# A recurrence in 256 steps: the order of two waits ahead of the same instruction, on ScalarE and VectorE

## The chip, the cores and the metric

The kernel runs on one core of a Trainium2 chip. The time is that of the device, in microseconds (us): 201.22 us before, the median of 3 runs (200.15 to 201.48).

## The reference

Two layers follow each other on x of 32 sequences, 256 steps, 256 features.

```python
# layer 0: the wavelet transform and its inverse, both scaled by one gate, come to x * gate
h = silu(cond @ W1.T + b1)
gate = sigmoid(h @ W2.T + b2)[:, None, :]
x = x + (v + a)                      # = x * (2 + gate)
# layer 1: a recurrence over the 256 steps
xW = einsum('ntd,dh->nth', x, Wx) + b
def step(prev_h, xw):
    next_h = tanh(prev_h @ Wh + xw)
    return next_h, next_h
x = x + swapaxes(h_t, 0, 1)          # h0 is cond
```

So there is a small gate product at the start, and then 256 steps, each of which needs the whole h of the step before it.

## The kernel before, in words

Features lie on the partitions, in two halves of 128 (`m` for the half that is written, `k` for the half that is read). Columns are steps times 32 sequences. All of x stays in SBUF as `x1`; it is scaled in place by the gate `g_t`, and once more into `x_ring`, which TensorE reads. h is written to `h_ring`, which has place for 4 steps. A turn is 4 steps (`TURN`), so there are 64 turns; `s` is a step's place in its turn.

- **TensorE** (PE; its weight loads are listed as PEld) runs a loop over turns. For each step it adds to PSUM the bias and x @ Wx ahead of time (`fill`), and then `recur`: Wh times h for `k = 0` once `h_ready[s][0]` is there, for `k = 1` once `h_ready[s][1]` is. The first half of a step's result lies in `bank_e`, the second in `bank_l`. The last product into each signals `z_whole[m]`. At `s = 0` there is nothing to fill. Every matmul is cut into four of 32 output columns; all have line L184.
- **ScalarE** (ACT) makes h: for each step `t` two ACTIVATE (tanh) of 128x32, L171, one from `bank_e` (`m = 0`) and one from `bank_l` (`m = 1`). Each waits for `z_whole[m]`. For even `t` from 4 on, that is 126 of the 256 steps, the first of them waits also for `out_ready`: VectorE's addition must have read what lies in the slot of `h_ring` that it writes, h of step `t - 4`.
- **VectorE** (DVE) runs, per turn, `scale` (L291) into `x_ring` and in place, and twice `add_out` (L303), which adds two steps of h to `x1` and signals `out_ready`. `add_out` waits for the last h that it reads (`h_ready[1][1]` or `h_ready[3][1]`) and for `x1_ready`, which is the in-place scale that it follows.
- **SyncE** (SP) loads x and stores finished columns of `x1` (L135), each store behind a count of `out_ready`. GpSimd clears one small tile at the start and then has nothing to do.

The engines' order is the order of the code. Of waits that stand ahead of one instruction in the code, the built program leaves the one that is written first on the instruction itself; each later one becomes a wait instruction of its own, ahead of the instruction. The lists of the order below name the waits as the engine comes to them: the last name in the brackets rides on the instruction that the row shows, those before it are instructions of their own. A row with one name has no wait instruction. The wait instructions take no place in the profile's busy time, and have no rows there.

Of the kernel before, what the change touches and what calls it, by code (L numbers as in the profile page):

```python
# [14 lines left out]
def build(nc, x, w1_cond, w2, wx, wh, b_rows, out):  # L15
# [8 lines left out]
    TURN, PART = 4, 2  # L24
    TURNS = T // TURN


    with ExitStack() as ctx:
# [3 lines left out]
        def sem(name):  # L32
            return ctx.enter_context(nc.semaphore(name))
# [39 lines left out]
        def high_half(tile):  # L73
            return tile.bitcast(BF16).rearrange("p (n two) -> p n two", two=2)[:, :, 1]


        def z_of(s, m, steps=1):
            part, of = divmod(s, PART)
            return bank_l[part][of][:, 0:B] if m else bank_e[part][:, of * B:(of + steps) * B]
# [11 lines left out]
        half_b_ready = sem("half_b_ready")  # L91
# [13 lines left out]
        h_ready = [[sem(f"h_ready_{s}{m}") for m in range(HALVES)] for s in range(TURN)]  # L105
        x1_ready = sem("x1_ready")
        out_ready = sem("out_ready")
# [34 lines left out]
        @block.scalar  # L142
        def _(act):
            act.dma_start(w1_t[:, 1, :], w1_cond[:, 1, :]).then_inc(w1_loaded[1], DMA)
            act.wait_ge(b_cleared, 1)
            act.dma_start(b_parts[32:97:32, :], b_rows).then_inc(b_loaded, DMA)


            act.wait_ge(ones_ready, 1)
            nc.scalar.activation(table_t[:], ones[:, 0:1], ACT.Tanh)  # L150
            for m in range(HALVES):
                act.wait_ge(z1_product, m + 1)
                if m == 0:
                    act.wait_ge(half_b_ready, 1)
                nc.scalar.activation(tanh_z[:, m, :], z_ps[0][m], ACT.Tanh, bias=half_b[:, m, 0:1],
                                     scale=0.5).then_inc(tanh_z1_ready, 1)
                nc.scalar.activation(z[:, m, :], z_ps[0][m], ACT.Identity, bias=w1_t[:, m, D + B:D + B + 1])\
                    .then_inc(z_ready, 1)
            for m in range(HALVES):
                act.wait_ge(z2_product, m + 1)  # L160
                nc.scalar.activation(tanh_z2[:, m, :], z_ps[1][m], ACT.Tanh, bias=half_b[:, m, 1:2],
                                     scale=0.25).then_inc(tanh_z2_ready, 1)

            for t in range(T):
                s = t % TURN
                for m in range(HALVES):
                    act.wait_ge(z_whole[m], t + 1)

                    if m == 0 and t >= TURN and t % 2 == 0:
                        act.wait_ge(out_ready, t // 2 - 1)  # L170
                    nc.scalar.activation(h_ring[:, m, s * B:(s + 1) * B], z_of(s, m), ACT.Tanh)\  # L171
                        .then_inc(h_ready[s][m], 1)

# [106 lines left out]
        @block.vector  # L280
        def _(dve):
            def steps_of(turn, part):
                first = (turn * TURN + part * PART) % CS * B
                return turn * TURN // CS, slice(first, first + PART * B)


            def scale(turn, part, in_place):
                c, cols = steps_of(turn, part)
                raw = x1[:, c, :, cols].rearrange("p k (s b) -> p k s b", b=B)
                ring = x_ring[:, :, part * PART * B:(part + 1) * PART * B].rearrange("p k (s b) -> p k s b", b=B)  # L290
                return nc.vector.tensor_tensor(raw if in_place else ring, raw,  # L291
                                               g_t[:].unsqueeze(2).to_broadcast([P, HALVES, PART, B]), ALU.mult)


            def scale_first(k):
                raw, ring = (a[:, k, 0:PART * B].rearrange("p (s b) -> p s b", b=B) for a in (x1[:, 0], x_ring))
                nc.vector.tensor_tensor(ring, raw, g_t[:, k, :].unsqueeze(1).to_broadcast([P, PART, B]), ALU.mult)\
                    .then_inc(first_input_ready, 1)

            def add_out(t, steps=2):  # L300
                c, cols = t // CS, slice(t % CS * B, (t % CS + steps) * B)
                s = t % TURN
                nc.vector.tensor_tensor(x1[:, c, :, cols], x1[:, c, :, cols], h_ring[:, :, s * B:(s + steps) * B],  # L303
                                        ALU.add).then_inc(out_ready, 1)

            nc.vector.memset(ones[:], 1.0).then_inc(ones_ready, 1)  # L306
            for k in range(HALVES):
                dve.wait_ge(w1_loaded[k], DMA)
            nc.vector.tensor_scalar(half_b[:], w1_t[:, :, D + B:], 0.5, None, ALU.mult)\  # L309
                .then_inc(half_b_ready, 1)  # L310
            for m in range(HALVES):
                dve.wait_ge(z_ready, m + 1)
                dve.wait_ge(tanh_z1_ready, m + 1)
                nc.vector.scalar_tensor_tensor(out=silu2[:, m, :], in0=tanh_z[:, m, :], scalar=1.0, in1=z[:, m, :],
                                               op0=ALU.add, op1=ALU.mult).then_inc(silu_ready, 1)
            dve.wait_ge(b_loaded, DMA)
            nc.vector.tensor_tensor(b_parts[64:97, :], b_parts[64:97, :], high_half(b_parts[64:97, :]), ALU.subtract)\
                .then_inc(b_ready, 1)
            dve.wait_ge(b_ready, 1)
            nc.vector.tensor_tensor(b_parts[96:97, :], b_parts[96:97, :], high_half(b_parts[96:97, :]), ALU.subtract)\  # L320
                .then_inc(b_ready, 1)

            dve.wait_ge(x_first_loaded, DMA)
            for m in range(HALVES):
                dve.wait_ge(tanh_z2_ready, m + 1)
                nc.vector.tensor_scalar(g_t[:, m, :], tanh_z2[:, m, :], 0.5, 2.5, ALU.mult, ALU.add)\
                    .then_inc(g_ready, 1)
                dve.wait_ge(g_ready, m + 1)
                scale_first(m)
            dve.wait_ge(x_loaded[0], DMA)  # L330
            scale(0, 1, in_place=False).then_inc(input_ready[1], 1)
            dve.wait_ge(first_input_ready, HALVES)
            scale(0, 0, in_place=True).then_inc(x1_ready, 1)
            dve.wait_ge(input_ready[1], 1)
            scale(0, 1, in_place=True).then_inc(x1_ready, 1)

            for turn in range(TURNS):
                t = turn * TURN
                more = turn + 1 < TURNS


                dve.wait_ge(h_ready[0 if turn else 1][1], turn + 1)
                if more:
                    if (t + TURN) % CS == 0:
                        dve.wait_ge(x_loaded[(t + TURN) // CS], DMA)
                    scale(turn + 1, 0, in_place=False).then_inc(input_ready[0], 1)
                else:
                    nc.vector.memset(x_ring[:, :, 0:PART * B], 0.0).then_inc(input_ready[0], 1)
                dve.wait_ge(h_ready[1][1], turn + 1)
                dve.wait_ge(x1_ready, 2 * turn + 1)  # L350
                add_out(t)
                if more:
                    dve.wait_ge(input_ready[0], turn + 1)
                    scale(turn + 1, 0, in_place=True).then_inc(x1_ready, 1)

                if more:
                    dve.wait_ge(h_ready[3][1], turn + 1)
                    dve.wait_ge(x1_ready, 2 * turn + 2)
                    add_out(t + 2)
                    scale(turn + 1, 1, in_place=False).then_inc(input_ready[1], 1)  # L360
                    dve.wait_ge(input_ready[1], turn + 2)
                    scale(turn + 1, 1, in_place=True).then_inc(x1_ready, 1)
                else:
                    dve.wait_ge(h_ready[2][1], TURNS)
                    dve.wait_ge(x1_ready, 2 * turn + 2)
                    add_out(t + 2, steps=1)
                    dve.wait_ge(h_ready[3][1], TURNS)
                    add_out(t + 3, steps=1)

# [33 lines left out]
```

## Time and profile before

| what | value |
|---|---|
| median of 3 runs | 201.22 us (200.15 to 201.48) |
| the profiled execution, its own time | 200.15 us |
| its span, first to last instruction | 198.4 us |
| PE, PEld busy | 178.2 us (90%), 166.3 us (84%) |
| DVE busy | 97.2 us (49%) |
| ACT busy | 77.1 us (39%) |
| granted TensorE clock, mean | 1.000 |

The profiled execution is one of the three runs, the fastest. Matmuls overlap each other, so 90% of PE's time is not work at its peak. The chain that ended last in the profile follows back from the last instruction to what released it.

### The profile page before, as it was taken

The numbers are of one execution on the slowest core, as the hardware profiler recorded it, in microseconds if no ns is written. First come the engines' busy times: TensorE is split into PE (matmuls) and PEld (weight loads), VectorE is DVE, ScalarE is ACT, GpSimd is POOL, SyncE is SP. The second block draws the span as 40 slices with busy tenths as digits, with TensorE's granted clock in tenths as the row PEclk, the third lists the DMA queues.
The fourth block names the chain that finished last, engine by engine and source line by source line (L and its number), as shares of the span: only waits on it lengthen the run. The fifth ranks groups of instructions, "written<-read, shape, count | busy, mean of one in ns | idle before, by whom it ended". The sixth has DMA issues, their size and how long they took to land.

```text
span 198.4 us, 33573 instructions
## 1 busy us (share of the span) xinstructions
PE 178.2 (90%) x16058; PEld 166.3 (84%) x16058; DVE 97.2 (49%) x395; ACT 77.1 (39%) x520; POOL 0.5 (0%) x5
## 2 busy tenths in 40 slices
PE   7679999999999999999999999999999999999995
PEld 4478898889888888988898888889888988888895
DVE  1424445554545455455545444554555454455543
ACT  4113344444433334444443333444444333344442
POOL 1000000000000000000000000000000000000000
DMA  6406999902002020200102020110202010020212
GB/s 150 178 7 209 406 416 406 360 4 106 0 19 88 0 107 0 106 0 36 69 2 106 0 107 0 52 54 2 106 0 106 0 73 35 0 107 0 106 53 53
DMA packets 6962, 17.99 MB, mean 91 GB/s; under 512 B 1699, under 2 KB 2726, under 8 KB 6950
## 3 DMA queue, kind: packets, MB, share of 16 engines
q1 hardware_dynamic: 6800, 17.71, 24.0%
q10 hardware_dynamic: 150, 0.15, 0.3%
q14 instruction: 9, 0.07, 0.1%
q8 instruction: 3, 0.05, 0.1%
HBM read 9.48 MB, written 8.39 MB: 90 GB/s over the span
## 4 chain that ended last, share of the span: by engine, by line
PE 86%; ACT 7%; issue 3%; DMA 2%; SPq 1%
PE bank_e L184 48%; PE bank_l L184 38%; ACT h_ring L171 7%; DMA wh_sb<-in_wh 2%; SPq L124 0%; SPq L123 0%; SPq L122 0%; SPq L121 0%
## 5 line engine op out<-in xcount | busy, mean ns | idle before, releaser
L184 PE MATMUL bank_e<-h_ring,wh_sb 128*32 128x32 f32 x4096 | 103.8, 201 | 14.7 <-ACT h_ring L171 14.0
L184 PE MATMUL bank_l<-h_ring,wh_sb 128*32 128x32 f32 x4096 | 100.0, 197 | 0.0
L184 PEld LDWEIGHTS bank_e<-h_ring,wh_sb 128*32 128x32 f32 x4096 | 76.5, 110 | 24.4 <-ACT h_ring L171 21.8
L171 ACT ACTIVATE h_ring<-bank_e 128x32 f32<-128x32 f32 x256 | 50.5, 197 | 115.6 <-PE bank_e L184 115.6
L303 DVE TENSOR_TENSOR x<-x,h_ring 128x128 f32<-128x128 f32 x129 | 37.5, 291 | 88.9 <-ACT h_ring L171 88.9
L184 PE MATMUL bank_l<-x_ring,wx_sb 128*32 128x32 f32 x4128 | 79.8, 200 | 0.0
L184 PEld LDWEIGHTS bank_l<-h_ring,wh_sb 128*32 128x32 f32 x4096 | 78.0, 112 | 0.0
L184 PE MATMUL bank_e<-x_ring,wx_sb 128*32 128x64 f32 x2064 | 74.3, 229 | 0.0
L184 PEld LDWEIGHTS bank_l<-x_ring,wx_sb 128*32 128x32 f32 x4128 | 62.1, 111 | 0.0
L184 PE MATMUL bank_l<-ones,b_parts 128*32 128x32 bf16 x1032 | 54.2, 181 | 0.0
L171 ACT ACTIVATE h_ring<-bank_l 128x32 f32<-128x32 f32 x256 | 50.3, 196 | 0.0
L184 PEld LDWEIGHTS bank_e<-x_ring,wx_sb 128*32 128x32 f32 x2064 | 45.2, 110 | 1.3 <-issue 1.3
L184 PEld LDWEIGHTS bank_l<-ones,b_parts 128*32 128x32 bf16 x1032 | 38.6, 98 | 0.0
L291 DVE TENSOR_TENSOR x<-x,g_t 128x128 f32<-128x128 f32 x128 | 36.8, 288 | 2.2
L291 DVE TENSOR_TENSOR x_ring<-x,g_t 128x128 f32<-128x128 f32 x127 | 36.1, 284 | 3.4 <-ACT h_ring L171 1.8
L184 PE MATMUL bank_e<-ones,b_parts 128*32 128x64 bf16 x516 | 30.2, 196 | 1.1 <-issue 1.1
L184 PEld LDWEIGHTS bank_e<-ones,b_parts 128*32 128x32 bf16 x516 | 17.9, 98 | 0.0
L178 PE MATMUL bank_e<-ones 128*128 128x256 bf16 x10 | 2.3, 419 | 1.1 <-DVE ones L306 1.1
L178 PEld LDWEIGHTS bank_e<-ones 128*128 128x128 bf16 x10 | 1.3, 143 | 1.5 <-DVE ones L306 1.0
L150 ACT ACT_TABLE_LOAD x1 | 1.3, 1283 | 2.5 <-issue 2.5
L184 PEld LDWEIGHTS bank_e<-w_t,wh_sb 128*32 128x32 f32 x16 | 0.3, 150 | 1.5 <-DMA wh_sb<-in_wh 1.5
L309 DVE TENSOR_SCALAR half_b<-w_t 128x4 f32<-128x4 f32 x1 | 0.2, 171 | 2.9 <-DMA w_t<-in_w_cond 2.9
(25 smaller groups left out, 10.8 us busy)
## 6 DMA issues: line engine op xcount, KB each, us to landing
x<-in_x SPq DMA_DIRECT2D x15, 512.0 KB, 9.3
out_dram<-x SPq DMA_DIRECT2D x15, 512.0 KB, 3.5
x<-in_x SPq DMA_DIRECT2D x1, 448.0 KB, 5.3
w_t<-in_w SPq DMA_DIRECT2D x1, 256.0 KB, 3.2
wx_sb<-in_wx SPq DMA_DIRECT2D x1, 256.0 KB, 4.6
wh_sb<-in_wh SPq DMA_DIRECT2D x1, 256.0 KB, 4.6
out_dram<-x SPq DMA_DIRECT2D x1, 256.0 KB, 2.4
w_t<-in_w_cond SPq DMA_DIRECT2D x1, 145.0 KB, 2.8
```

The source lines that it names most:

```text
L150: nc.scalar.activation(table_t[:], ones[:, 0:1], ACT.Tanh)
L171: nc.scalar.activation(h_ring[:, m, s * B:(s + 1) * B], z_of(s, m), ACT.Tanh)\
L178: nc.tensor.matmul(idle_ps, ones[:], ones[:, 0:1].to_broadcast([P, 256]), start=True, stop=True)
L184: done = nc.tensor.matmul(out[q:q + 32], weights[:, q:q + 32], moving, start=start, stop=stop, skip_group_check=True)
L291: return nc.vector.tensor_tensor(raw if in_place else ring, raw, g_t[:].unsqueeze(2).to_broadcast([P, HALVES, PART, B]), ALU.mult)
L303: nc.vector.tensor_tensor(x1[:, c, :, cols], x1[:, c, :, cols], h_ring[:, :, s * B:(s + steps) * B], ALU.add).then_inc(out_ready, 1)
L309: nc.vector.tensor_scalar(half_b[:], w1_t[:, :, D + B:], 0.5, None, ALU.mult)\
```

## The change

Waits ahead of the same instruction change their order in the code, and one is added. No computing instruction, DMA or tile changes.

```diff
             nc.scalar.activation(table_t[:], ones[:, 0:1], ACT.Tanh)
+            act.wait_ge(half_b_ready, 1)
             for m in range(HALVES):
                 act.wait_ge(z1_product, m + 1)
-                if m == 0:
-                    act.wait_ge(half_b_ready, 1)
                 nc.scalar.activation(tanh_z[:, m, :], z_ps[0][m], ACT.Tanh, bias=half_b[:, m, 0:1],
                                      scale=0.5).then_inc(tanh_z1_ready, 1)
...
             for t in range(T):
                 s = t % TURN
+
+                if t >= TURN and t % 2 == 0:
+                    act.wait_ge(out_ready, t // 2 - 1)
                 for m in range(HALVES):
                     act.wait_ge(z_whole[m], t + 1)
-
-                    if m == 0 and t >= TURN and t % 2 == 0:
-                        act.wait_ge(out_ready, t // 2 - 1)
                     nc.scalar.activation(h_ring[:, m, s * B:(s + 1) * B], z_of(s, m), ACT.Tanh)\
                         .then_inc(h_ready[s][m], 1)
...
+                dve.wait_ge(x1_ready, 2 * turn + 1)
                 dve.wait_ge(h_ready[1][1], turn + 1)
-                dve.wait_ge(x1_ready, 2 * turn + 1)
                 add_out(t)
                 if more:
                     dve.wait_ge(input_ready[0], turn + 1)
                     scale(turn + 1, 0, in_place=True).then_inc(x1_ready, 1)
+                dve.wait_ge(x1_ready, 2 * turn + 2)
 
                 if more:
                     dve.wait_ge(h_ready[3][1], turn + 1)
-                    dve.wait_ge(x1_ready, 2 * turn + 2)
                     add_out(t + 2)
...
                 else:
                     dve.wait_ge(h_ready[2][1], TURNS)
-                    dve.wait_ge(x1_ready, 2 * turn + 2)
                     add_out(t + 2, steps=1)
+                    dve.wait_ge(h_ready[3][0], TURNS)
                     dve.wait_ge(h_ready[3][1], TURNS)
                     add_out(t + 3, steps=1)
```

ScalarE's list of steps 3 to 6, before (`bank_e` rows are `m = 0`):

```order
L171 ACTIVATE h_ring<-bank_e 128x32 [waits z_whole_0]
L171 ACTIVATE h_ring<-bank_l 128x32 [waits z_whole_1]
L171 ACTIVATE h_ring<-bank_e 128x32 [waits out_ready,z_whole_0]
L171 ACTIVATE h_ring<-bank_l 128x32 [waits z_whole_1]
L171 ACTIVATE h_ring<-bank_e 128x32 [waits z_whole_0]
L171 ACTIVATE h_ring<-bank_l 128x32 [waits z_whole_1]
L171 ACTIVATE h_ring<-bank_e 128x32 [waits out_ready,z_whole_0]
L171 ACTIVATE h_ring<-bank_l 128x32 [waits z_whole_1]
```

The same steps, changed:

```order
L170 ACTIVATE h_ring<-bank_e 128x32 [waits z_whole_0]
L170 ACTIVATE h_ring<-bank_l 128x32 [waits z_whole_1]
L170 ACTIVATE h_ring<-bank_e 128x32 [waits z_whole_0,out_ready]
L170 ACTIVATE h_ring<-bank_l 128x32 [waits z_whole_1]
L170 ACTIVATE h_ring<-bank_e 128x32 [waits z_whole_0]
L170 ACTIVATE h_ring<-bank_l 128x32 [waits z_whole_1]
L170 ACTIVATE h_ring<-bank_e 128x32 [waits z_whole_0,out_ready]
L170 ACTIVATE h_ring<-bank_l 128x32 [waits z_whole_1]
```

At each even step `z_whole_0` and `out_ready` have changed places: `z_whole_0` is now the wait instruction of its own, and `out_ready` rides on the ACTIVATE.

VectorE's list of the last turn, before (`h_ready_31` is `h_ready[3][1]`):

```order
L348 MEMSET x_ring 128x2x64 [waits h_ready_01]
L303 TENSOR_TENSOR x<-x,h_ring 128x2x64 [waits x1_ready,h_ready_11]
L303 TENSOR_TENSOR x<-x,h_ring 128x2x32 [waits x1_ready,h_ready_21]
L303 TENSOR_TENSOR x<-x,h_ring 128x2x32 [waits h_ready_31]
L28 UNCONDITIONAL_BRANCH
```

The same place, changed:

```order
L347 MEMSET x_ring 128x2x64 [waits h_ready_01]
L302 TENSOR_TENSOR x<-x,h_ring 128x2x64 [waits h_ready_11,x1_ready]
L302 TENSOR_TENSOR x<-x,h_ring 128x2x32 [waits h_ready_21,x1_ready]
L302 TENSOR_TENSOR x<-x,h_ring 128x2x32 [waits h_ready_31,h_ready_30]
L28 UNCONDITIONAL_BRANCH
```

Every `add_out` now has its `h_ready` in a wait instruction of its own; the last one, which had one wait, has two.

## Rows read from the trace of the kernel before

**Rows 1.** The page's fourth part: shares of the chain that ended last.

```profile
PE 86%; ACT 7%; issue 3%; DMA 2%; SPq 1%
```

**Rows 2.** Timeline of ACT, steps 122 to 126: start, length, what.

```profile
100.24 0.20 ACT L171 ACTIVATE h_ring<-bank_e 128x32 f32<-128x32 f32 x1 [0.43 <-PE bank_e L184]
100.33 0.20 ACT L171 ACTIVATE h_ring<-bank_l 128x32 f32<-128x32 f32 x1
100.96 0.20 ACT L171 ACTIVATE h_ring<-bank_e 128x32 f32<-128x32 f32 x1 [0.43 <-PE bank_e L184]
101.05 0.20 ACT L171 ACTIVATE h_ring<-bank_l 128x32 f32<-128x32 f32 x1
101.68 0.20 ACT L171 ACTIVATE h_ring<-bank_e 128x32 f32<-128x32 f32 x1 [0.43 <-PE bank_e L184]
102.39 0.20 ACT L171 ACTIVATE h_ring<-bank_e 128x32 f32<-128x32 f32 x1 [0.43 <-PE bank_e L184]
103.11 0.20 ACT L171 ACTIVATE h_ring<-bank_e 128x32 f32<-128x32 f32 x1 [0.43 <-PE bank_e L184]
```

**Rows 3.** Timeline of PEld, the same steps: first weight loads of `recur`, and one fill.

```profile
100.49 0.16 PEld L184 LDWEIGHTS bank_e<-h_ring,wh_sb 128*32 128x32 f32 x8
...
100.61 0.16 PEld L184 LDWEIGHTS bank_e<-h_ring,wh_sb 128*32 128x32 f32 x8
...
101.20 0.11 PEld L184 LDWEIGHTS bank_e<-h_ring,wh_sb 128*32 128x32 f32 x1
...
101.92 0.16 PEld L184 LDWEIGHTS bank_e<-h_ring,wh_sb 128*32 128x32 f32 x8 [0.33 <-ACT h_ring L171]
...
102.17 0.14 PEld L184 LDWEIGHTS bank_e<-ones,b_parts 128*32 128x32 bf16 x4
...
102.64 0.16 PEld L184 LDWEIGHTS bank_e<-h_ring,wh_sb 128*32 128x32 f32 x8
```

**Rows 4.** Busy time by stretch; last columns are granted clock, DMA share, GB/s.

```profile
0.00:15.00 15.00, 10.56 (x434) 8.28 (x434) 4.43 (x19) 4.08 (x16) 0.52 (x5) 1.00 0.37 111
...
60.00:195.00 135.00, 124.58 (x11662) 117.47 (x11654) 69.36 (x282) 54.47 (x376) 0.00 (x0) 1.00 0.13 48
```

**Rows 5.** Timeline of the start: DVE, PEld and ACT around the gate product.

```profile
3.79 0.20 ACT L150 ACTIVATE table_t<-ones 128x1 f32<-128x1 bf16 x1
...
4.19 0.29 ACT L155 ACTIVATE tanh_z<-gate_bank,half_b 128x32 f32<-128x32 f32 x1 [0.20 <-PE gate_bank L184]
...
3.85 0.17 DVE L309 TENSOR_SCALAR half_b<-w_t 128x4 f32<-128x4 f32 x1 [2.85 <-DMA w_t<-in_w_cond]
4.69 0.19 DVE L314 SCALAR_TENSOR_TENSOR silu<-tanh_z,z 128x32 f32<-128x32 f32 x1 [0.67 <-ACT z L157]
...
5.00 0.60 PEld L184 LDWEIGHTS bank_l<-silu,w_t 128*32 128x32 f32 x32 [0.72 <-DMA w_t<-in_w]
```

**Rows 6.** ScalarE's load of half of W1: its issue, and from issue to landing.

```profile
0.73 0.42 ACTq L144 DMA_DIRECT2D w_t<-in_w_cond  x1
...
w_t<-in_w_cond ACTq DMA_DIRECT2D x1, 145.0 KB, 3.0
```

**Rows 7.** The start of the chain that ended last: start, length, what.

```profile
2.79 4.60 DMA wh_sb<-in_wh
7.43 0.45 PE bank_e L184 x16
```

**Rows 8.** Timeline of DVE: the end of the gate, then one turn in steady work.

```profile
6.74 0.23 DVE L297 TENSOR_TENSOR x_ring<-x,g_t 128x64 f32<-128x64 f32 x1
...
101.28 0.29 DVE L303 TENSOR_TENSOR x<-x,h_ring 128x128 f32<-128x128 f32 x1 [0.95 <-ACT h_ring L171]
101.49 0.28 DVE L291 TENSOR_TENSOR x_ring<-x,g_t 128x128 f32<-128x128 f32 x1
```

**Rows 9.** Timeline of the end: the last addition and the last store.

```profile
196.15 0.23 DVE L303 TENSOR_TENSOR x<-x,h_ring 128x64 f32<-128x64 f32 x1 [0.49 <-ACT h_ring L171]
...
196.41 0.37 SPq L135 DMA_DIRECT2D out_dram<-x  x1
```

## The prediction

> **What bounds the kernel now.** I read the page's chain first: 86% of it lies on PE and 7% on ACT [rows 1]. That says that the recurrence is the bound, not which of the two engines could be late without harm. For that I read the timelines of one turn in the middle. The reader is to see three things in them.
>
> First, the steps are even. The tanh of the first half starts at 100.24, 100.96, 101.68, 102.39 and 103.11, that is every 0.72 us [rows 2]; over 135 us there are 376 ACTIVATE, 188 steps, so 0.718 us each [rows 4]. By the spacing, 100.24 is step 122, and 101.68 and 103.11 are even steps too.
>
> Second, TensorE stands waiting for this tanh at every step, or is ready for it on the dot. The tanh at 100.24 ends at 100.44, and the first weight load of the next `recur` starts at 100.49; at 100.96 it is 101.16 to 101.20, at 101.68 101.88 to 101.92, at 102.39 102.59 to 102.64 [rows 2, 3]. The gap is 0.04 to 0.05 us in all four places of a turn, with much filled before (three of them) or nothing (the one with 0.33 us of idle). So no place in the turn has slack between the end of the first tanh and the products that need it. The path of a step is: tanh of the first half 0.20, the release of PE 0.05, then 0.47 until the products of both halves of h have released the next tanh.
>
> Third, the second half's tanh is not quite on that path. It ends at 100.33 + 0.20 = 100.53, a release of 0.05 makes 100.58, and the weight load that needs it starts at 100.61 [rows 2, 3], behind the products of `k = 0`, which are still being issued. It has some 0.03 us of slack, and if both tanh move together nothing is lost there.
>
> **The change part by part.** No work is added or removed. What moves is which of two waits rides on the instruction and which is an instruction of its own ahead of it.
>
> *ScalarE, 126 even steps.* Before, the wait instruction is for `out_ready`, which is satisfied long before; it is passed while the engine would idle anyway (0.43 us ahead of each first tanh [rows 2]), and the tanh itself then stands armed for `z_whole_0`. That this costs nothing can be read: even steps, with two waits, and odd steps, with one, are spaced by the same 0.72 [rows 2]. Changed, the engine stands in the wait instruction until `z_whole_0` arrives, and must then pass it, take up the ACTIVATE, and check `out_ready`, which has been there for long. Everything after the arrival is new time on the path. How much?
>
> The trace of before has two places in which the late wait is the one in an instruction of its own. On PE, the first product with silu waits in one instruction for silu and then carries the wait for w2. The silu instruction ends at 4.69 + 0.19 = 4.88, the weight load starts at 5.00 [rows 5], a gap of 0.12; with the wait on the instruction PE's gap is 0.05 [rows 2, 3]. The price is 0.07. On DVE, `half_b` waits in one instruction for ScalarE's half of W1 and carries the wait for the other half. That load is issued at 0.73 and takes 3.0, so it lands at about 3.73 [rows 6]; `half_b` starts at 3.85 [rows 5], a gap of 0.12. With the wait on the instruction DVE starts 0.03 after its releaser (the tanh at 101.05 ends at 101.25, the addition starts at 101.28 [rows 2, 8]). The price is 0.09. ScalarE itself shows only an upper bound: `half_b` ends at 3.85 + 0.17 = 4.02, and the ScalarE instruction that has its wait ahead starts at 4.19 [rows 5], 0.17 later, some of which goes to the product that it also needs; less 0.02 for a plain release, at most 0.15. The lower bound is 0, if the hardware passed a satisfied second wait for nothing; a gain is excluded here, since the even steps today show no cost that could go. I take 0.07. It is PE's price, from a pair released by an engine whose end is in the trace, while DVE's rests on a landing time read to 0.1 us.
>
> 126 x 0.07 = 8.8 us, all on the path, since the gaps of [rows 2, 3] have no slack at either place of an even step. The second tanh follows the first by 0.09 today [rows 2] and can follow it as closely when both are late; even if it doesn't move, it is not what is late.
>
> The Trainium skill (Advanced Engine Details and Errata, Clock Domains) has VectorE's sequencer at 0.96 GHz and those of TensorE and ScalarE at 1.2 GHz. If the price is sequencer time, DVE's 0.09 would be 0.07 on ScalarE, an estimate by that page, and 126 steps 9.1 us, where DVE's price as its row has it would make 11.3.
>
> *VectorE, each `add_out`.* It starts some 0.09 later, by DVE's own row. Who waits? The scale into `x_ring` behind it runs from 101.49 to 101.77, and PE's fill that needs it starts at 102.17 [rows 8, 3]: 0.40 of cover, so nothing. `out_ready` of the addition of steps 122 and 123, at 101.28 to 101.57, is wanted by the tanh of step 126, at 103.11 [rows 2]: 1.5 of cover. Stores other than the last are 0.09 later with nobody behind. Cost 0, and 0.09 per turn (5.8 us in 64) if that cover were gone.
>
> *VectorE, the last addition.* It has now two waits, the late one on its own: + 0.07. The last store starts at 196.41, right when the addition that starts at 196.15 has ended [rows 9], so this is on the path: + 0.1 us.
>
> *ScalarE, the gate.* `z1_product` is now the wait instruction of its own: the first gate tanh starts 0.07 later. The gate ends with the scale at 6.74 to 6.97 [rows 8]; PE waits for the load of Wh until 7.43 [rows 7] and runs Wh and bias first. Cover 0.4 us at least, cost 0.
>
> Sum: 8.8 + 0.1 = 8.9 us. The profiled execution took 200.15 us, its span 198.4, so 1.75 lies around it; changed, span 207.3 and time 209.0. The median of before, 201.22, is 1.07 above this execution, so against it the forecast is 210.1 us.
>
> **The rivals.**
>
> *A. Nothing changes.* Two satisfied checks in either order may take the same time, if ScalarE could take up the next instruction while it stands in the wait. For: the instruction counts on ScalarE are equal, and ScalarE is 39% busy. Against: the two places above, on the two other engines, show 0.07 and 0.09. Time 201.2. The Trainium skill (Perfetto Trace Analysis, Per-engine timelines) draws an ACT instruction's wait in a queue that the sequencer fills ahead, and the wait of a sequencer-only instruction in the sequencer itself. By that page this rival falls and the forecast stands; the two rows agree.
>
> *B. Faster.* If the hardware, against the list of the order, held back on the wait written last, then before would pay at each even step and the change would take that away: 126 x 0.07, 8.8 us less, 192.4. It decides if an even step is longer than an odd one today by 0.07. Rows 2 say 0.72 for both. That leaves it very little.
>
> *C. Only half of the steps pay.* In a turn PE idles visibly at one place only (0.33 at `s = 0`, [rows 3]); at the others the fill ends about when the tanh comes. If at `s = 2` the fill ended later than the tanh and hid the delay, 63 steps would pay: 4.4 us, 205.7. Against: the same gap of 0.04 to 0.05 at all four places.
>
> *D. ScalarE's price is larger*, between 0.10 and its bound of 0.15: 12.6 to 18.9 us, 213.9 to 220.2. For: ScalarE has no row of its own that is tight. Against: both other engines are at 0.09 or under.
>
> *E. The clock falls.* PE idles more: 0.07 in every second step, 5% of the time. The granted clock is 1.00 even in the first 15 us, where PE is busy 10.56 of 15, 70% [rows 4]; in the changed steps it stays near 88%. Were it to fall from 2.4 to 1.2 GHz for good, the 0.47 of products per step would at most double: up to 120 us more in 256 steps, 321.
>
> **How the numbers follow.** Forecast, with a price of 0.045 to 0.10 on ScalarE: 0.78. A 0.06, B 0.02, C 0.05, D 0.08, E 0.01. The price's ends give 201.22 + 5.7 + 0.1 = 207.0 and 201.22 + 12.6 + 0.1 = 213.9. With the spread of the runs (200.15 to 201.48) at the lower end, and since the most part of the chance lies at the middle, the range is 206.4 to 213.6, and leaves A, B, C, E and most of D out. Runs here lie within 0.7% of each other, so 1% (2 us) is what tells a change from none. Faster 0.02 (B), within 1% 0.06 (A), slower 0.92.
>
> **What would show it.** In the timeline of ACT, the first tanh would start at distances of 0.79 (to an even step) and 0.72 (to an odd one) in turn, and the idle ahead of it would be 0.50 and 0.43. The gap between the tanh's end and PE's weight load would stay 0.04 to 0.05, and PE's idle ahead of `recur` would grow from 0.33 to 0.40 where it is read at an even step. ACT's and PE's instruction lengths and the clock stay. VectorE's additions would start 0.10 behind the tanh that releases them instead of 0.03, and nobody would wait for them. Equal steps of 0.72 would mean A, unequal with the excess only at one of two even places C. I am wrong too if the excess lies between the tanh and PE rather than ahead of the tanh.

## The result and the profile after

The changed kernel takes 207.75 us (median of 4 runs, 206.93 to 208.17), beside 200.69 us of the kernel before (4 runs, 198.98 to 201.48): 1.036 times as long, 95% interval 1.028 to 1.044. That is 7.1 us more. The forecast was 8.9 more, 210.1 us, range 206.4 to 213.6.

The profiled execution took 206.96 us, its span is 205.1. ScalarE's timeline of one turn and a half in the middle answers to [rows 2] (start, length, what, idle ahead):

```profile
100.43 0.20 ACT L170 ACTIVATE h_ring<-bank_e 128x32 f32<-128x32 f32 x1 [0.43 <-PE bank_e L183]
100.52 0.20 ACT L170 ACTIVATE h_ring<-bank_l 128x32 f32<-128x32 f32 x1
101.21 0.20 ACT L170 ACTIVATE h_ring<-bank_e 128x32 f32<-128x32 f32 x1 [0.49 <-PE bank_e L183]
101.30 0.19 ACT L170 ACTIVATE h_ring<-bank_l 128x32 f32<-128x32 f32 x1
101.93 0.20 ACT L170 ACTIVATE h_ring<-bank_e 128x32 f32<-128x32 f32 x1 [0.43 <-PE bank_e L183]
...
102.71 0.20 ACT L170 ACTIVATE h_ring<-bank_e 128x32 f32<-128x32 f32 x1 [0.49 <-PE bank_e L183]
```

To an even step it is now 0.78 (100.43 to 101.21, 101.93 to 102.71), to an odd one 0.72 as before (101.21 to 101.93). The idle ahead of the first tanh is 0.49 and 0.43 in turn, where it was 0.43 throughout. So the price of an even step is 0.06 us, and it lies ahead of the tanh. The chain of work that ended last shows it from inside, at the even step of 101.21 (start, length, what):

```profile
101.11 0.02 PE bank_e L183
101.13 0.02 issue
101.15 0.02 ACTq L169
101.16 0.04 issue
101.21 0.21 ACT h_ring L170
101.42 0.04 issue
101.46 0.25 PE bank_e L183 x5
```

ACTq L169 is the wait instruction itself: 0.02 after the products' end it is passed, it takes 0.02, and 0.04 later the tanh starts. In the kernel before, the chain has nothing between the products' end and the tanh but the first of these pieces:

```profile
101.65 0.02 issue
101.68 0.21 ACT h_ring L171
```

So the arrival itself is noticed as fast as before, and the 0.06 is the wait instruction, 0.02, and the 0.04 until the tanh starts. How much of these 0.04 is taking up the tanh and how much the look at its own satisfied wait is not separated by any run.

The gap behind the tanh is 0.04 as before, and PE's timeline agrees: its first weight load comes at 101.46, after 0.39 of idle, where [rows 3] had 0.33.

```profile
101.46 0.16 PEld L183 LDWEIGHTS bank_e<-h_ring,wh_sb 128*32 128x32 f32 x8 [0.39 <-ACT h_ring L170]
```

Over a long stretch, the row that answers to [rows 4] has 360 ACTIVATE in 135 us, 180 steps of 0.75, the mean of 0.72 and 0.78; the granted clock is 1.00 as before.

```profile
60.00:195.00 135.00, 122.12 (x11170) 112.54 (x11164) 66.66 (x270) 51.80 (x360) 0.00 (x0) 1.00 0.12 47
```

Two things were not forecast. Two steps, 20 and 174, are stretched by 0.22 and 0.28 over their like. Around step 20 the timeline of ACT has

```profile
26.12 0.20 ACT L170 ACTIVATE h_ring<-bank_e 128x32 f32<-128x32 f32 x1 [0.49 <-PE bank_e L183]
26.47 0.20 ACT L170 ACTIVATE h_ring<-bank_l 128x32 f32<-128x32 f32 x1 [0.16 <-issue]
27.05 0.20 ACT L170 ACTIVATE h_ring<-bank_e 128x32 f32<-128x32 f32 x1 [0.39 <-PE bank_e L183]
```

where the second tanh stands 0.35 behind the first instead of 0.09, with nothing to wait for: the release column says issue. And the start, which here means all that lies ahead of step 12, took less time in this execution. Step 12 starts at 20.12,

```profile
20.12 0.20 ACT L170 ACTIVATE h_ring<-bank_e 128x32 f32<-128x32 f32 x1 [0.49 <-PE bank_e L183]
```

and in the kernel before at 21.18:

```profile
21.18 0.20 ACT L171 ACTIVATE h_ring<-bank_e 128x32 f32<-128x32 f32 x1 [0.43 <-PE bank_e L184]
```

The two spans can then be added up. Before step 12 the changed one is 1.06 ahead. Behind step 12 there are 121 even steps, 121 x 0.06 = 7.3, with the two long ones 7.8; the last addition brings 0.07. That is 7.8 + 0.07 - 1.06 = 6.8; the spans of 205.1 and 198.4 are 6.7 apart as rounded. The stalls and the shorter start, neither of them forecast, pull in opposite directions and in part hide each other.

At the end, the last addition starts 0.10 behind the tanh that releases it, where it was 0.03 in [rows 9]; the last store follows at 203.19.

```profile
202.63 0.20 ACT L170 ACTIVATE h_ring<-bank_l 128x32 f32<-128x32 f32 x1
```

```profile
202.93 0.23 DVE L302 TENSOR_TENSOR x<-x,h_ring 128x64 f32<-128x64 f32 x1 [0.50 <-ACT h_ring L170]
```

### The profile page after: what moved, and what is told of

Same layout as the page of the kernel before. It is cut to its first block, busy times and chain, and to the rows that moved or that the text cites. A ratio compares the mean times of both kernels' runs of the same rounds, so it can differ in the third digit from the quotient of the medians.

```text
span 205.1 us, 33574 instructions
## 1 busy us (share of the span) xinstructions
PE 181.2 (88%) x16058; PEld 165.3 (81%) x16058; DVE 97.3 (47%) x395; ACT 76.7 (37%) x520; POOL 0.5 (0%) x5
## 4 chain that ended last, share of the span: by engine, by line
PE 84%; ACT 6%; issue 4%; DMA 2%; SPq 1%; ACTq 1%
PE bank_e L183 48%; PE bank_l L183 36%; ACT h_ring L170 6%; DMA wh_sb<-in_wh 2%; ACTq L169 1%; SPq L124 0%; SPq L123 0%; SPq L122 0%; SPq L121 0%
## 5 line engine op out<-in xcount | busy, mean ns | idle before, releaser
L170 ACT ACTIVATE h_ring<-bank_l 128x32 f32<-128x32 f32 x256 | 49.8, 194 | 0.2 <-issue 0.2
(25 smaller groups left out, 10.8 us busy)
```

## The experiments

Below, a wait is called late where the wait that arrives last stands in an instruction of its own. The theory: a late wait costs, because the instruction behind it must be taken up after the arrival; the price is paid once per such arrival on the path of the recurrence, and by nothing else in the change. The rivals: that VectorE's part carries some of it; that it hangs on the even steps' place or on a fill; that wait instructions cost wherever they stand. Rows with the same figure under "before" ran on the same chip and share the runs of before.

| kernel | us, median | before | ratio (95%) | over before |
|---|---|---|---|---|
| ScalarE's part alone | 207.43 | 200.46 | 1.036 (1.027 to 1.044) | 7.0 |
| VectorE's part alone | 200.05 | 200.46 | 0.997 (0.993 to 1.001) | -0.4 |
| all steps late | 217.15 | 200.46 | 1.081 (1.073 to 1.090) | 16.7 |
| two early waits | 200.39 | 200.46 | 1.001 (0.996 to 1.006) | -0.1 |
| second half late | 205.38 | 199.48 | 1.027 (1.021 to 1.034) | 5.9 |
| one place late | 203.52 | 199.48 | 1.022 (1.015 to 1.028) | 4.0 |
| two behind the late one | 210.27 | 199.48 | 1.055 (1.048 to 1.062) | 10.8 |
| TensorE late | 221.01 | 199.48 | 1.108 (1.102 to 1.114) | 21.5 |
| three more ahead | 208.16 (1 run) | 200.45 | | 7.7 |
| warm start | 200.60 | 200.45 | 1.002 (0.998 to 1.005) | 0.2 |

### ScalarE's part alone

```diff
                 s = t % TURN
+                if t >= TURN and t % 2 == 0:
+                    act.wait_ge(out_ready, t // 2 - 1)
                 for m in range(HALVES):
                     act.wait_ge(z_whole[m], t + 1)
-                    if m == 0 and t >= TURN and t % 2 == 0:
-                        act.wait_ge(out_ready, t // 2 - 1)
```

> Only ScalarE's recurrence has the changed order (126 even steps, z_whole_0 in the wait instruction, out_ready on the tanh); VectorE and the gate are as before. If the whole price is the late wait on ScalarE: even steps 0.06 longer, 7.6 us, and some single stalls of 0.25 as seen at two steps, so 7 to 8 us over before, no different from the whole change. If VectorE's part carried some of the loss (additions 0.07 later, 128 of them), this kernel would be clearly faster than the whole change, by up to 4 to 9 us.

7.0 us over before, the same ratio as the whole change. Its steps are 0.78 and 0.72, and the long ones are again 20 and 174. The whole loss is in these lines.

### VectorE's part alone

```diff
-                dve.wait_ge(h_ready[1][1], turn + 1)
                 dve.wait_ge(x1_ready, 2 * turn + 1)
+                dve.wait_ge(h_ready[1][1], turn + 1)
                 add_out(t)
...
+                dve.wait_ge(x1_ready, 2 * turn + 2)
                 if more:
                     dve.wait_ge(h_ready[3][1], turn + 1)
-                    dve.wait_ge(x1_ready, 2 * turn + 2)
...
-                    dve.wait_ge(x1_ready, 2 * turn + 2)
                     add_out(t + 2, steps=1)
+                    dve.wait_ge(h_ready[3][0], TURNS)
                     dve.wait_ge(h_ready[3][1], TURNS)
```

> Only VectorE has the changed order; ScalarE is as before. If nobody waits for the additions: all steps 0.72, the last store 0.07 later, the time that of before within its spread. If the additions are on a path: 0.07 per turn or more, 4.5 us or more over before. The additions should start 0.09 behind the release instead of 0.02 in either case.

No difference. The price is there and covered: in its timelines the tanh of 100.25 ends at 100.45 and the addition starts at 100.54, 0.09 behind it where it was 0.03, and ScalarE's steps stay at 0.72. Over all additions of this kernel the median gap is 0.102 where it was 0.032: VectorE's price is 0.07.

```profile
100.25 0.20 ACT L171 ACTIVATE h_ring<-bank_l 128x32 f32<-128x32 f32 x1
100.87 0.20 ACT L171 ACTIVATE h_ring<-bank_e 128x32 f32<-128x32 f32 x1 [0.43 <-PE bank_e L184]
...
101.59 0.20 ACT L171 ACTIVATE h_ring<-bank_e 128x32 f32<-128x32 f32 x1 [0.43 <-PE bank_e L184]
```

```profile
100.54 0.29 DVE L303 TENSOR_TENSOR x<-x,h_ring 128x128 f32<-128x128 f32 x1 [0.41 <-ACT h_ring L171]
```

### All steps late

```diff
+                if t >= TURN:
+                    act.wait_ge(out_ready, t // 2 - 1)
                 for m in range(HALVES):
                     act.wait_ge(z_whole[m], t + 1)
-                    if m == 0 and t >= TURN and t % 2 == 0:
-                        act.wait_ge(out_ready, t // 2 - 1)
```

> All 252 steps from step 4 on wait for z_whole_0 in a wait instruction and carry out_ready (which odd steps did not have before; it is satisfied long before). If a late arrival in a wait instruction costs 0.06 each time: every step 0.78, 15.1 us over before. If the price hung on something of the even steps (their place in the turn, VectorE's work beside them): odd steps stay 0.72, 7.6 us over before.

16.7 us over before. Every step is 0.78 with 0.49 of idle ahead, odd ones too (100.29 and 101.84 are of one parity, 101.06 of the other):

```profile
100.29 0.20 ACT L170 ACTIVATE h_ring<-bank_e 128x32 f32<-128x32 f32 x1 [0.49 <-PE bank_e L183]
...
101.06 0.20 ACT L170 ACTIVATE h_ring<-bank_e 128x32 f32<-128x32 f32 x1 [0.49 <-PE bank_e L183]
...
101.84 0.20 ACT L170 ACTIVATE h_ring<-bank_e 128x32 f32<-128x32 f32 x1 [0.49 <-PE bank_e L183]
```

252 x 0.06 = 15.1; four long steps (60, 103, 188, 231) add 0.9, and the start was longer in this profile. The start, up to step 12, took 14.2 us in it and 12.5 in that of before. The loss goes with the number of late arrivals, not with the even steps.

### Two early waits

```diff
                     act.wait_ge(z_whole[m], t + 1)
-                    if m == 0 and t >= TURN and t % 2 == 0:
+                    if m == 0 and t >= TURN:
                         act.wait_ge(out_ready, t // 2 - 1)
+                        act.wait_ge(ones_ready, 1)
```

> Before, with two wait instructions ahead of the first tanh of each of 252 steps, both satisfied long before, and z_whole_0 left on the tanh. If only what stands behind the arrival costs: all steps 0.72, time as before. If wait instructions cost wherever they stand, there are 378 more of them: at 0.06 each 22.7 us over before; at the 0.02 that one is executed for, 7.6.

No difference; steps of 0.72 with 0.43 of idle ahead, and no long step.

```profile
100.11 0.20 ACT L172 ACTIVATE h_ring<-bank_e 128x32 f32<-128x32 f32 x1 [0.43 <-PE bank_e L185]
...
100.83 0.20 ACT L172 ACTIVATE h_ring<-bank_e 128x32 f32<-128x32 f32 x1 [0.43 <-PE bank_e L185]
```

One correction to the expectation: the built program puts both early waits into one wait instruction, so there were 126 more of these and not 378, and 126 in which a second wait was added. The rule given with the kernel, each later wait in an instruction of its own, thus holds for two waits; of three, two share one. A wait that has been satisfied costs nothing ahead of the armed instruction, here even with two in one instruction.

### Second half late

```diff
                 for m in range(HALVES):
+                    if m == 1 and t >= TURN:
+                        act.wait_ge(ones_ready, 1)
                     act.wait_ge(z_whole[m], t + 1)
```

> The first tanh is as before; the second tanh of each of 252 steps waits for z_whole_1 in a wait instruction and carries a wait for ones_ready, satisfied since the start. The prediction gave the second tanh 0.03 of slack, ahead of the products that need it. With a price of 0.06 and that slack, a step grows by 0.03 (a little less where the turn's last step has 0.04 of slack): 7 to 8 us over before. Without any slack: 15.1. If the second tanh is not on the path at all: as before.

5.9 us over before, steps of 0.74. The second tanh starts 0.15 behind the first (100.76 and 100.91), where it was 0.09: its price is 0.06 too.

```profile
100.76 0.20 ACT L173 ACTIVATE h_ring<-bank_e 128x32 f32<-128x32 f32 x1 [0.39 <-PE bank_e L186]
100.91 0.20 ACT L173 ACTIVATE h_ring<-bank_l 128x32 f32<-128x32 f32 x1
```

On PE the weight load that needs it stands 0.15 behind the one of the first half, 0.03 more than the 0.12 of [rows 3]. So some 0.03 of the 0.06 is swallowed by the slack that the prediction read, and a little more behind it: a step grows by 0.02 only.

```profile
101.01 0.16 PEld L186 LDWEIGHTS bank_e<-h_ring,wh_sb 128*32 128x32 f32 x8 [0.35 <-ACT h_ring L173]
101.06 0.16 PEld L186 LDWEIGHTS bank_l<-h_ring,wh_sb 128*32 128x32 f32 x8
101.16 0.16 PEld L186 LDWEIGHTS bank_e<-h_ring,wh_sb 128*32 128x32 f32 x8
```

252 x 0.02 = 5.0, and two long steps 0.6; the other 0.3 lies within the spread of the start. The expectation of 7 to 8 was too high. What takes the last 0.01 between the weight load and the next tanh is not settled.

### One place late

```diff
                 for m in range(HALVES):
+                    late = m == 0 and t >= TURN and t % 4 == 2
+                    if late:
+                        act.wait_ge(out_ready, t // 2 - 1)
                     act.wait_ge(z_whole[m], t + 1)
-                    if m == 0 and t >= TURN and t % 2 == 0:
+                    if m == 0 and t >= TURN and t % 4 == 0:
                         act.wait_ge(out_ready, t // 2 - 1)
```

> Of the even steps only those at s = 2 (63 steps) have the late wait in the wait instruction; those at s = 0 are as before. TensorE has a fill at this place ahead of the products. If the delay passes whole at both places: these steps 0.78, all others 0.72, 3.8 us over before, half of the whole change. If the fill hid it: as before.

4.0 us over before: 63 x 0.06 = 3.8, and one long step (174) 0.3. The idle of 0.49 stands at one step in four.

```profile
100.24 0.20 ACT L174 ACTIVATE h_ring<-bank_e 128x32 f32<-128x32 f32 x1 [0.43 <-PE bank_e L187]
...
101.02 0.20 ACT L174 ACTIVATE h_ring<-bank_e 128x32 f32<-128x32 f32 x1 [0.49 <-PE bank_e L187]
...
101.73 0.20 ACT L174 ACTIVATE h_ring<-bank_e 128x32 f32<-128x32 f32 x1 [0.43 <-PE bank_e L187]
...
102.45 0.20 ACT L174 ACTIVATE h_ring<-bank_e 128x32 f32<-128x32 f32 x1 [0.43 <-PE bank_e L187]
```

A fill ahead of the products hides nothing of it. Step 20, long in the changed kernel, is not long here: it stands at the same place in ScalarE's list, but the wait that arrives last is back on the tanh.

### Two behind the late one

```diff
                 for m in range(HALVES):
+                    if m == 0 and t >= TURN and t % 2 == 0:
+                        act.wait_ge(out_ready, t // 2 - 1)
+                        act.wait_ge(ones_ready, 1)
                     act.wait_ge(z_whole[m], t + 1)
-                    if m == 0 and t >= TURN and t % 2 == 0:
-                        act.wait_ge(out_ready, t // 2 - 1)
```

> At the 126 even steps three waits: z_whole_0 in a first wait instruction, a satisfied one in a second, a satisfied one on the tanh. If the price is made of instructions that are taken up one after another behind the arrival: more than 0.06, by the 0.02 that a wait instruction is executed for and what lies around it, 0.08 to 0.12 in all, 10 to 15 us over before. If it is a fixed price for a late arrival: 7 to 8 us as the change.

10.8 us over before; the even steps are 0.80 to 0.81, with 0.51 of idle ahead; the same two steps as in the change are long, by 0.5 together.

```profile
100.50 0.20 ACT L171 ACTIVATE h_ring<-bank_e 128x32 f32<-128x32 f32 x1 [0.43 <-PE bank_e L184]
...
101.31 0.20 ACT L171 ACTIVATE h_ring<-bank_e 128x32 f32<-128x32 f32 x1 [0.51 <-PE bank_e L184]
```

Here too the expectation had the built program wrong: `z_whole_0` and the satisfied wait stand in one wait instruction. The price goes from 0.06 to 0.08: a satisfied second wait behind the late one costs 0.02. So it is not a fixed price for a late arrival: it grows with what the engine has still to do once it has come. This rests on one comparison, of one wait with two.

### TensorE late

```diff
                     for k in range(HALVES):
+                        if k == 0:
+                            pe.wait_ge(ones_ready, 1)
                         pe.wait_ge(h_ready[s][k], turn)
```

> ScalarE and VectorE as before; on TensorE the wait for the first half of h becomes a wait instruction of its own at all 256 steps, and a satisfied one rides on the first weight load. By the pair of the start TensorE's price is 0.06 to 0.07: 15.4 to 17.9 us over before. If TensorE also loses that its following instructions stood ready behind the armed one, more than that: the products of a step would take longer than 0.45 from the first weight load.

21.5 us over before, all steps 0.80: 256 x 0.08 = 20.5, the rest lies in the start. A step's price is more than that of the pair at the start. The chain of one step shows where:

```profile
101.41 0.21 ACT h_ring L171
101.61 0.14 issue
101.75 0.22 PE bank_e L184 x2
```

The tanh takes as long as before; the idle ahead of it is 0.51 instead of 0.43, all of it PE's lateness. From the end of the tanh until PE's weight load it is 0.11 instead of 0.05 (tanh at 99.81 to 100.01, load at 100.12 in the rows below), which is the price of 0.06 (the 0.14 in the chain runs on to the first product). The other 0.02 lies in the products: from the first weight load of a step to the next tanh it is 0.49, in the median of all steps, and 0.47 before. It is lost among the first half of the products: the seventeenth weight load follows the first by 0.137 instead of 0.119. In [rows 3] eight weight loads of one bank stand together at this place of the turn; here they come in broken groups:

```profile
99.81 0.20 ACT L171 ACTIVATE h_ring<-bank_e 128x32 f32<-128x32 f32 x1 [0.51 <-PE bank_e L184]
```

```profile
100.12 0.15 PEld L184 LDWEIGHTS bank_e<-h_ring,wh_sb 128*32 128x32 f32 x5
100.18 0.11 PEld L184 LDWEIGHTS bank_l<-h_ring,wh_sb 128*32 128x32 f32 x1
```

It may be that the products behind the armed first one stood ready before and are here taken up only after the arrival. No run shows it, and the pattern alone doesn't either: the kernel before has a broken group at 101.20 in [rows 3], in a step that is no longer than the others.

### Three more ahead

```diff
-            nc.scalar.activation(table_t[:], ones[:, 0:1], ACT.Tanh)
+            for j in range(4):
+                nc.scalar.activation(table_t[:, j:j + 1], ones[:, 0:1], ACT.Tanh)
```

on top of ScalarE's part alone (`table_t` has four columns for it).

> ScalarE's recurrence as changed, with three more tanh of one column at the start (0.2 us or less each, under the wait for the gate product), so that every later instruction stands three places further on in ScalarE's list. With the change alone, steps 20 and 174 were 0.22 and 0.28 longer than the others, and their late wait instructions stood at places 62 and 447, remainders 62 and 63 by 128. If such a stall comes where a late wait instruction has that place: now steps 70 and 224 (places 190 and 575) are the long ones, and 20 and 174 are 0.78 as their neighbours. If it hangs on the step (loads of x, stores, VectorE): 20 and 174 stay.

Steps 70 and 224 are the long ones, by 0.17 and 0.29; 20 and 174 are like their neighbours. Around step 70:

```profile
64.96 0.20 ACT L171 ACTIVATE h_ring<-bank_e 128x32 f32<-128x32 f32 x1 [0.49 <-PE bank_e L184]
65.27 0.20 ACT L171 ACTIVATE h_ring<-bank_l 128x32 f32<-128x32 f32 x1
65.85 0.20 ACT L171 ACTIVATE h_ring<-bank_e 128x32 f32<-128x32 f32 x1 [0.39 <-PE bank_e L184]
```

The long steps hang on the place in ScalarE's list, counted from the first instruction that the profile has of it. The instruction that starts late is each time the one at place 64 of 128: in the change the second tanh of step 20 (place 64) and the first of step 174 (448), here the second of step 70 (192) and the first of step 224 (576). The late wait stands one or two places ahead of it. The same rule gives the others: with all steps late the late wait instructions of steps 60, 103, 188 and 231 stand at places 190, 319, 574 and 703 (remainders 62 and 63 by 128), with the second half late those of 125 and 198 at 447 and 703. In that last kernel the late wait of step 15 stands at place 62 and its step is not longer: there place 64 is the wait instruction for the next step, which comes 0.35 behind the tanh at place 63, in time in which the engine is idle anyway. The kernel before and the one with two early waits have no long step. This kernel ran once, but its profile decides between the two expectations.

### Warm start

```diff
-            keep_warm(3)
+            keep_warm(6)
```

> The kernel before with twice the idle products (24 instead of 12) ahead of the load of Wh, so that TensorE has no gap there. The change's difference is blurred by the first 12 steps, which take 11.1 to 14.2 us in the executions so far, with weight loads of h 0.157 long until some 10 to 19 us and 0.106 after. If the gap ahead of Wh sets when they become short: the short ones come earlier and the time falls by up to 1 us against before. If the gap at the entry of TensorE's loop sets it: as before.

No difference in 12 runs against 17. The first 12 steps of the profiles took from 11.2 to 14.2 us over all kernels, and here 14.0. The start accounts for the spread of the runs, 3 us: in the four profiled executions whose steps are all 0.72 behind step 12 (before, VectorE's part alone, two early waits, warm start) the time less the moment at which step 12 starts is 178.9 to 179.1 us, while the times themselves go from 199.25 to 201.66.

Part of it is TensorE's clock. The page of this kernel has, in slices of 5 us,

```profile
PE   6759999999999999999999999999999999999995
...
PEclk9975999999999999999999999999999999999999
```

Taken finer, the granted clock is 1.00 up to 12 us, 0.50 (that is 1.2 GHz) from 13 to 19, and 1.00 again from 20 on; TensorE did nothing from 11.5 to 13.6. Of the steps in that stretch three take 1.17 us instead of 0.72. In the profile of two early waits the clock is 0.50 from 9 to 11 us, in those of second half late and TensorE late from 10 to 16, and there too one step or two take 1.17. The profiles of before and of the change have 1.00 throughout, but steps of 1.17 as well, and weight loads of h that take 0.20 to 0.21 per group of eight early on and 0.16 later. At about the same time one has, before,

```profile
15.30 0.20 PEld L184 LDWEIGHTS bank_e<-h_ring,wh_sb 128*32 128x32 f32 x8 [0.34 <-ACT h_ring L171]
```

and the change:

```profile
14.38 0.16 PEld L183 LDWEIGHTS bank_e<-h_ring,wh_sb 128*32 128x32 f32 x8 [0.39 <-ACT h_ring L170]
```

So the lower clock was probably there too and the record of it is missing; that is inferred from the lengths. Step 1 takes 0.72 with the added products, where it took 1.17 before, and the slow stretch comes later, behind the pause from 11.5 to 13.6. Whether the products moved it is open, since with one place late, without them, step 1 takes 0.72 too. The clock is not the whole of it either: in that last profile no step takes 1.17, and its first 12 steps still took 12.5.

Nor is it shown that the start is the same in all kernels. ScalarE's part alone took 12.4 us for these steps in its profile, before 12.5, though five of them are 0.06 longer. And by its steps each of these two, the change and ScalarE's part alone, should be some 8.1 us over before, 126 x 0.06 and the two long steps, but the medians say 7.1 and 7.0. The missing 1 us lies ahead of step 12; whether the change brings it or four runs each drew it by chance is open.

## Why the prediction was right, and where it was off

**The bound.** Right: no slack between the first tanh and PE at any of the four places. One place late and all steps late passed the whole price on, at places with and without a fill.

**The second tanh's slack of 0.03.** Right in size: of 0.06, 0.03 reached the weight load. But the step grew by 0.02, so there was a little more than read.

**ScalarE, 126 even steps.** The mechanism was right; the term was mis-sized: 0.06 and not 0.07, 7.6 us and not 8.8. PE's pair was the right one to take, but its gaps of 0.12 and 0.05 are known to 0.01 each, and the TensorE-late kernel has it at 0.06 for the same wait. An error of 0.01 times 126 is 1.3 us. DVE's price was read as 0.09 from a landing time known to 0.1; it is 0.07 (VectorE's part alone, and the last addition of the change).

The Trainium skill (Advanced Engine Details and Errata, Clock Domains) puts VectorE's sequencer at 0.8 times the clock of ScalarE's and TensorE's. If the price is sequencer time, the 0.07 of VectorE would be 0.056 on ScalarE, an estimate by that page, and ScalarE and TensorE should pay the same; the 0.06 of both, up to TensorE's first weight load, agree.

**VectorE's additions.** Right that nobody waits; each is 0.07 later, not 0.09.

**The last addition and the gate.** Right. The last addition is 0.07 later. The gate is later too, at 6.88 instead of 6.74 for its last scale: 0.07 of it by the changed order, the other 0.07 because `half_b` itself started at 3.92 instead of 3.85, behind a load. PE waits for Wh until 7.64, so nothing comes of it:

```profile
7.60 0.04 issue
7.64 0.44 PE bank_e L183 x16
```

**What the sum left out.** The stalls of two steps, + 0.5, which the profile of before couldn't show, and a start that was some 1 us shorter. The forecast of + 8.9 then goes to + 7.1 as follows: the price - 1.2, the stalls + 0.5, the start - 1.1. The last two are luck: they hide each other in part, and neither was thought of. The absolute forecast was 0.5 too high besides: it stood on a median of 201.22 from three runs, which one more run put at 200.69, and the runs beside the experiments at 199.5 to 200.5.

**The rivals.** A (no change) and B (faster) fell with the first timeline; two early waits shows the half of A that is true, that a satisfied wait is free when it stands ahead. C (one place hidden) fell with the same timeline, since 101.21 and 102.71 are the two even places of a turn and both pay; one place late confirms it. D (a price over 0.10) fell. E (the clock) fell: 1.00 in the long stretch. But what the prediction took from the first 15 us, a granted clock of 1.00 with PE 70% busy, does not hold up: steps of 1.17 lie there, the length that steps at 0.50 have in the profile of warm start. They are in the kernel before as in the changed one, and a step at 0.50 is 0.45 longer, close to the 0.47 that the prediction put as its most.

No version here beats the kernel before. In its recurrence the wait that arrives last already rides on the instruction it releases, everywhere.

## What to carry to other kernels

Where an instruction waits for several things, the one that arrives last must ride on the instruction, and the others stand ahead of it; in this build that means the one that arrives last is written first. Look at the built order, not at the code: it read here the other way round. Of a chain of N dependent steps a price of 0.06 us is paid N times, while on an engine with cover (VectorE here) the same slip costs nothing. And when kernels differ by a few us, compare them step by step in a steady stretch: the start alone moved the time by 3 us here.

## What the runs showed of the hardware that was not expected

- A satisfied second wait in the wait instruction behind the late one adds 0.02 us on ScalarE (0.06 to 0.08).
- On TensorE a late wait in an instruction of its own costs 0.08 per step, 0.06 until the first weight load and 0.02 more in the products behind it.
- The instruction at place 64 of each 128 of ScalarE's list starts 0.22 to 0.29 us late when a late wait instruction stands one or two places ahead of it, and the step is up to that much longer. The same places cost nothing where the wait that arrives last rides on the tanh. Moving the list by three places moved the stall as expected; what the engine does in that time is not shown.
- The first 12 steps vary by 3 us between executions. In four profiles some of them, at a granted clock of 0.50, took 1.17 us instead of 0.72; six others, those of before and of the change among them, have such steps with 1.00 on record.
